# A four-batch vision-tower kernel: the recurrence of the next batch moves into the present FFN, with a smaller hidden layer buffer and two probability buffers

## The chip, the cores and the metric

One core of one Trainium2 chip runs the kernel. The time is that of the device, in microseconds (us), from one launch. Three runs of the kernel before took 1047.3, 1047.42 and 1045.87 us; the median is 1047.3. TensorE does matmuls and transposes into PSUM, VectorE (DVE) elementwise work, reductions and scans, ScalarE (ACT) activations and copies with a scale and a bias, GpSimd (POOL) small powers and indirect DMAs, and SyncE (SP) the plain DMAs. Each engine takes its own instructions strictly in order and waits on semaphores.

## The reference, cut to what matters

```python
h = tok(x)                                  # x: 4 batches of 1024 tokens, 256 channels
h = h + attn(layernorm(h))
h = h + ffn(layernorm(h))

def tok(x):      # per token: a tanh layer 256->128->1, softmax over an axis of length 1, weights times x
def attn(x):     # RWKV block
    xn = ln1(x); xk, xv, xr = mixes of xn and xn shifted by one token
    k, v, r = xk @ Wk.T, xv @ Wv.T, xr @ Wr.T
    # wkv: a running maximum pp and two first-order recurrences aa, bb along the 1024 tokens
    p = max(pp, u + k); y = (exp(pp-p)*aa + exp(u+k-p)*v) / (exp(pp-p)*bb + exp(u+k-p))
    x = x + (sigmoid(r) * y) @ Wo.T
    xn2 = ln2(x); xk2, xr2 = mixes
    return x + sigmoid(xr2 @ Wrf.T) * (relu(xk2 @ Wkf.T)**2 @ Wvf.T)    # hidden width 1024
def ffn(x):      # mixture of depths: the 512 of 1024 tokens with the largest gate attend
    gate = sigmoid(x @ Wg); idx = top_k(gate, 512); s = x[idx]
    o = softmax(16 heads of q k^T / 4) v @ Wo2
    return zeros; out[idx] = o * gate[idx]
```

## The kernel before, in words

There is one program of hand-written instruction lists, one per engine, with semaphores between them. Everything works on one batch of 1024 tokens at a time, as two blocks of 128 channels by 1024 tokens or as eight tiles of 128 tokens. The four batches run as a software pipeline: `LAPS` calls `iteration(b, a, c, n)` on each engine with `a = b-1`, `c = b-2` and `n = b+1` (or None), and a `tail` follows. In lap b:

- Batch b goes through its recurrence (`wkv`, steps 0 to 17 for each channel block d; three scans and 15 elementwise instructions of 128x1024 on VectorE per block, eight exponentials and logarithms on ScalarE), the output projection (`output`), the second norm (`norm2`), the FFN (`hidden`, `hidden_products`, `ffn_gate`), the router and the ranking of its tokens (`rank`), after which GpSimd scatters the kept rows into DRAM (`scatter`, eight indirect DMAs).
- Batch a, whose kept rows come back through `SEL`, gets queries, keys and values (`kept`, `query_key`, `own_values`, `stack`) and 32 tiles of scores whose row maxima VectorE takes (`query_scores`, `maxima`). The first two of its 16 attention steps come at the lap's end.
- Batch c does attention steps 2 to 15 (`attend`: per step TensorE makes two pairs of transposed scores in `key_scores`, ScalarE two exponentials in `exps`, TensorE the products with the values in `values`), while VectorE and ScalarE do the recurrence of b. Then come its sums, `head_output`, and a scatter-add to the output.
- Batch n gets its token weights, pooling, first norm and projections k, v, r in the second half of the lap.

PSUM is three banks (`banks`), two pairs of banks (`pairs`) and one bank `PO`. `Ring.claim` waits until the use of the same slot two or three uses back has been emptied: the pairs are shared, in program order, by turned inputs, the tanh layer, queries and keys, stacks, every score tile and every exponential. So score tile i waits for the maximum of tile i-2, and `key_scores` of a step waits for the exponentials of the step before. The order of the work is the order in which `iteration` is written on each engine; nothing reorders it at run time.

The exponentials of a step go to two of four probability buffers `SLOTS` (two in `PR`, one in `AT`, one in `SEL`). The hidden layer is made in halves of 512 tokens: ScalarE writes relu to `V2`, its square to `HID` (all of `VR`), 8 blocks of 128x512. Because `AT` and `SEL` are probability buffers, the kept rows of batch a are read into `SEL` only when all attention steps of c are done (line 364, wait on `values_done`).

Of the kernel before, what the change touches and what calls it, by code (L numbers as in the profile page):

```python
# [9 lines left out]
BF16 = mybir.dt.bfloat16  # L10
# [60 lines left out]
def vit_tower(nc, x, vectors, tok_w1, tok_b1, tok_w2, tok_b2, w_k, w_v, w_r, w_o,  # L71
# [3 lines left out]
    with ctx:  # L75
# [48 lines left out]
        with nc.sbuf_tensor("EQUAL", [P, NT, P], BF16) as EQUAL:  # L124
            pass
# [46 lines left out]
        with nc.sbuf_tensor("QHL", [P, 2, CH, CAP], F32R) as QHL:  # L172
# [4 lines left out]
        LG = EB[:, :, :].rearrange("p c t -> p (c t)")  # L177
        GT = [EE[:, :], PP[:, 1:T + 1]]
# [5 lines left out]
        VT = VR[:, 0, :, :].rearrange("p a t -> p (a t)").rearrange("p (t c) -> p t c", c=C)  # L184
        E1, E2 = MB[:, 0, :], MB[:, 1, :]
# [6 lines left out]
        SLOTS = [PR[:, 0, :, :], PR[:, 1, :, :], AT[:, :, :],  # L192
                 SEL[:, :, :].rearrange("p t c -> p (t c)").rearrange("p (i n) -> p i n", n=CAP)]

        MHL = OT[0:H // 2, 2:4, :].bitcast(F32R)

        RWIDE = [wide.rearrange("p (g t w) -> p g t w", g=2, t=KT) for wide in GT]

# [22 lines left out]
        s_pv = sem("values_done", 16)  # L221
# [67 lines left out]
        s_counted = sem("all_counted", 1)  # L289
# [22 lines left out]
        bank_emptied = {}  # L312
# [37 lines left out]
        def _(eng):  # L350
# [7 lines left out]
            def kept(a, c):  # L358

                eng.wait_ge(s_scat[0], upto(a, s_scat, 16 * NT))  # L360
                rows = kept_d.rearrange("(t p) c -> p t c", p=P)
                if c is not None:
                    eng.wait_ge(s_pv[0], upto(c, s_pv, 16))
                sp.dma_start(SEL[:, :, :], rows[:, :, 0:C]).then_inc(s_sel[0], 16)
                if c is not None:
                    eng.wait_ge(s_add[0], upto(c, s_add, 16 * KT))
                sp.dma_start(SELG[:, :, :], rows[:, :, C:C + 2]).then_inc(s_selg[0], 16)
# [18 lines left out]
            def iteration(b, a, c, n):  # L386
                if n is not None:
                    load_x(n)
                if a is not None:
                    kept(a, c)  # L390
                    max_rows(a, 0)
                store(b, 0)
                store(b, 1)
                if a is not None:
                    max_rows(a, 1)
# [9 lines left out]
            kept(B - 1, B - 2)  # L405
# [9 lines left out]
        def _(eng):  # L415
# [48 lines left out]
            def iteration(b, a, c, n):  # L464
# [4 lines left out]
                third_norm(b, 0)  # L469
                if n is not None:  # L470
                    first_norm(n)
                third_norm(b, 1)
# [19 lines left out]
        def _(eng):  # L492
# [49 lines left out]
            def rank_clear(b):  # L542

                eng.wait_ge(s_room[0], 3)
                eng.wait_ge(s_oT[0], upto(max(b - 1, 0), s_oT, 0))
                pe.matmul(PO[:, 0:NT], NONE[:, :], NONE[:, 0:NT], start=True, stop=False)

            def rank_counts(b, s):

                for t in range(NT):  # L550
                    if t == s:
                        eng.wait_ge(s_cnt[0], upto(b, s_cnt, 3 * s + 3))
                        pe.matmul(PO[:, t:t + 1], EQUAL[:, s, :], ONE[:, :], start=False, stop=False)
                    eng.wait_ge(s_cnt[0], upto(b, s_cnt, 3 * s + (1 if t <= s else 2)))
                    m = pe.matmul(PO[:, t:t + 1], ABOVE[:, s % 4, P * t:P * t + P], ONE[:, :],
# [3 lines left out]
                else:  # L559
                    m.then_inc(s_counted[0], 1)  # L560
# [1113 lines left out]
```

## Time and profile before

| | |
|---|---|
| median of three runs | 1047.3 us |
| the profiled execution | 1048.9 us, its span 1046.7 us |
| TensorE (PE) busy | 801.5 us, 77% of the span |
| VectorE (DVE) busy | 632.1 us, 60% |
| ScalarE (ACT) busy | 454.8 us, 43% |
| GpSimd (POOL) busy | 107.9 us, 10% |
| mean granted TensorE clock | 0.852 of full |

A row of a table of stretches gives the stretch in us from the span's start, its length, then for PE, PEld (weight loads), DVE, ACT and POOL the busy time with the number of instructions, the granted TensorE clock as a share of full, the share of the DMA engines and GB/s. A row of instructions in order of time gives start, duration of the group, engine, line, operation, output and inputs by name, shapes, count, and in brackets the idle time before it with what ended it. A row of groups gives shapes, count, busy time, mean ns of one, and idle time before with what ended it. L607 is line 607 of the kernel before.

### The profile page before, as it was taken

To read this page: it belongs to the slowest core of one execution; us is meant where nothing else is said; L and a number is where in the kernel's file an instruction comes from. 1 tells how busy PE (TensorE), PEld (TensorE's weight loads), DVE (VectorE), ACT (ScalarE), POOL (GpSimd) and SP (SyncE) were. 2 spreads that over 40 slices of the span, in tenths; PEclk is the share of its full clock that TensorE was granted. 3 is DMA by queue.
4 is the path that set the end of the run, shared out by engine and by line. 5 is a ranking of instruction groups with operands and counts; after the bars stand their busy time and mean duration, and the time that the engine had idled before them with its cause. 6 is when DMAs were issued, how large, how long until landed. Compare 5 with 4: busy or idle time off the path is not lost.

```text
span 1046.7 us, 9529 instructions
## 1 busy us (share of the span) xinstructions
PE 801.5 (77%) x3428; PEld 434.2 (41%) x3428; DVE 632.1 (60%) x1098; ACT 454.8 (43%) x575; POOL 107.9 (10%) x103
## 2 busy tenths in 40 slices
PE   4450699970499978966989888768889967896894
PEld 3220476630345636412646545313546453352223
DVE  1688706689755697886735778795726863108511
ACT  2143175243164432496356322694445315741381
POOL 0100001031000010320020010400020003020002
PEclk8585699985699999886999999977989996995588
DMA  8000000011000000100010000000010000010001
GB/s 286 0 0 1 0 1 21 20 51 30 0 1 1 1 23 23 49 13 1 21 21 1 23 1 24 18 3 0 21 21 1 23 23 22 21 21 2 1 4 20
DMA packets 19804, 21.23 MB, mean 20 GB/s; under 512 B 4269, under 2 KB 17319, under 8 KB 19504
## 3 DMA queue, kind: packets, MB, share of 16 engines
q1 hardware_dynamic: 15920, 16.42, 4.9%
q0 software_dynamic: 3840, 4.22, 2.4%
q8 instruction: 28, 0.46, 0.2%
q14 instruction: 16, 0.13, 0.0%
HBM read 11.96 MB, written 10.78 MB: 22 GB/s over the span
## 4 chain that ended last, share of the span: by engine, by line
PE 47%; DVE 27%; ACT 12%; issue 9%; DMA 1%; POOL 1%; SPq 0%; DVEq 0%; POOLq 0%; ACTq 0%
PE PA L607 8%; PE PA L619 8%; PE PA L573 6%; DVE NM L1474 5%; PE PA L584 3%; PE PO L712 3%; PE PA L597 3%; PE PC L743 2%; PE PC L640 2%; PE PC L675 2%; PE PC L695 2%; ACT PR L1030 2%; DVE XN L1324 2%; DVE STATS L1189 2%; PE PC L523 2%
## 5 line engine op out<-in xcount | busy, mean ns | idle before, releaser
L1474 DVE TENSOR_REDUCE NM<-PC 128x2 f32<-128x1024 f32 x128 | 151.3, 1218 | 129.3 <-PE PC L675 129.2
L607 PE MATMUL PA<-MA,WKF 128*128 128x512 f32 x256 | 132.0, 650 | 0.6 <-DVE MA L1392 0.6
L619 PE MATMUL PA<-WVF,VR 128*128 128x256 f32 x512 | 117.1, 385 | 0.0
L619 PEld LDWEIGHTS PA<-WVF,VR 128*128 128x128 f32 x512 | 96.9, 192 | 19.8 <-issue 7.5
L584 PE MATMUL PA<-WO,KB 128*128 128x256 f32 x128 | 36.7, 453 | 85.5 <-DVE KB L1352 85.5
L695 PE MATMUL PC<-QS,KS 64*128 64x512 f32 x256 | 68.9, 570 | 41.2 <-ACT PR L1030 18.9
L675 PE MATMUL PC<-KS,QS 64*128 64x512 f32 x256 | 70.1, 567 | 32.5 <-DVE NM L1474 20.9
L983 ACT ACTIVATE V<-PA 128x512 f32<-128x512 f32 x64 | 38.2, 597 | 90.4 <-PE PA L607 90.3
L422 POOL TENSOR_TENSOR RS<-VE,HALF 128x4 f32<-128x4 f32 x16 | 16.3, 1020 | 590.9 <-DVE VE L1417 348.1
L695 PEld LDWEIGHTS PC<-QS,KS 64*128 64x128 f32 x256 | 26.7, 220 | 116.3 <-ACT PR L1030 54.1
L1030 ACT ACTIVATE PR<-PC 128x1024 f32<-128x1024 f32 x64 | 62.3, 1029 | 27.9 <-PE PC L695 27.8
L607 PEld LDWEIGHTS PA<-MA,WKF 128*128 128x128 f32 x256 | 47.6, 201 | 55.4 <-issue 50.6
L584 PEld LDWEIGHTS PA<-WO,KB 128*128 128x128 f32 x128 | 28.9, 232 | 96.7 <-issue 51.3
L675 PEld LDWEIGHTS PC<-KS,QS 64*128 64x128 f32 x256 | 26.3, 213 | 93.1 <-DVE NM L1474 49.9
L418 POOL TENSOR_TENSOR HOLD<-HALF 128x1 f32<-128x1 f32 x25 | 17.3, 694 | 270.9 <-ACT EE L1046 195.6
L892 ACT ACTIVATE XN<-PA,VEC 128x512 f32<-128x512 f32 x32 | 23.7, 777 | 49.4 <-PE PA L506 49.0
L712 PE MATMUL PO<-PR,VV 128*32 128x512 f32 x256 | 43.1, 753 | 1.4 <-DVE RANK L1463 0.8
L436 POOL DMA_INDIRECT kept_d<-KBT,RANK x32 | 41.4, 1295 | 9.0 <-issue 9.0
L712 PE MATMUL PO<-AT,VV 128*32 128x512 f32 x128 | 40.5, 717 | 1.3 <-ACT SEL L1030 1.3
L985 ACT ACTIVATE VR<-V 128x512 f32<-128x512 f32 x64 | 40.3, 630 | 2.0
L712 PE MATMUL PO<-SEL,VV 128*32 128x512 f32 x128 | 40.5, 717 | 0.0
L920 ACT ACTIVATE VR<-PA 128x512 f32<-128x512 f32 x32 | 19.1, 597 | 49.0 <-PE PA L573 49.0
(179 smaller groups left out, 1386.5 us busy)
## 6 DMA issues: line engine op xcount, KB each, us to landing
HXS<-in_x SPq DMA_DIRECT2D x4, 1024.0 KB, 5.4
out_tokens<-XA SPq DMA_DIRECT2D x8, 512.0 KB, 3.0
SEL<-kept_d SPq DMA_DIRECT2D x4, 512.0 KB, 3.6
WKF<-in_w_kf SPq DMA_DIRECT2D x1, 1024.0 KB, 6.8
WVF<-in_w_vf SPq DMA_DIRECT2D x1, 1024.0 KB, 9.0
WK<-in_w_k SPq DMA_DIRECT2D x2, 256.0 KB, 6.5
WV<-in_w_v SPq DMA_DIRECT2D x2, 256.0 KB, 6.7
WO<-in_w_o SPq DMA_DIRECT2D x1, 512.0 KB, 9.8
```

The lines of the kernel that those rows point to most:

```text
L436: pool.indirect_dma_start(out=kept_d, out_offset=bass.IndirectOffsetOnAxis(ap=RANK[:, t:t + 1], axis=0), in_=KBT[:, t, :], in_offset=None, ...
L573: m = pe.matmul(dst, w[:, c, P * d:P * d + P], src[:, c, TQ * q:TQ * q + TQ], start=c == 0, stop=c == CH - 1)
L584: m = pe.matmul(dst[:, C * j:C * j + C], KB[:, d, P * t:P * t + P], WO[:, d, :], start=d == 0, stop=d == CH - 1)
L607: m = pe.matmul(dst, WKF[:, c, P * block:P * block + P], MA[:, c, TQ * q:TQ * q + TQ], start=c == 0, stop=c == CH - 1)
L619: m = pe.matmul(dst[:, C * j:C * j + C], HID[:, f, P * t:P * t + P], WVF[:, f, :], start=f == 0, stop=f == NF - 1)
L675: m = pe.matmul(dst[:, r, :], QS[64 * r:64 * r + 64, j, P * t:P * t + P], KS[64 * r:64 * r + 64, j, :], start=True, stop=True)
L695: m = pe.matmul(dst[:, i, :], KS[64 * i:64 * i + 64, j, P * t:P * t + P], QS[64 * i:64 * i + 64, j, :], start=True, stop=True)
L712: m = pe.matmul(PO[32 * i:32 * i + 32, :], VV[:, t, 4 * g + i, :], probs[:, i % 2, :], start=t == 0, stop=t == KT - 1, tile_position=(0, 3 ...
L983: act.activation(tmp, src, ACT.Relu).then_inc(s_relu[0], 1)
L985: act.activation(HID[:, f % NF, :], tmp, ACT.Square).then_inc(s_hid[0], 1)
L1030: act.activation(SLOTS[(2 * step + n) % 4], src, ACT.Exp, scale=0.25).then_inc(s_p[0], 1)
L1474: dve.tensor_reduce(NM[:, t, 2 * j:2 * j + 2], src, AX.X, ALU.max, negate=True).then_inc(s_nm[0], 1)
```

## The change

The recurrence of batch n, which was the head of lap n, is now spread over the second half of lap b = n-1: `recur` on VectorE and ScalarE between maxima, FFN and router. That of batch 0 stands ahead of the laps. Batch c has only its sums and `head_output` left in a lap; all 16 attention steps of a stand at the end of lap b. For that:

- `HID` holds a quarter (256 tokens) of the hidden layer, all 8 blocks in half of `VR`. `hidden` makes two blocks of 256 tokens per bank, so there are again 16 units, of twice as many matmuls at half the columns. ScalarE squares in place.
- v of the next batch goes to `AT` and `SEL`, r to the other half of `VR`. Batches 0 to 2 have therefore two probability buffers, `EARLY` in `PR`; batch 3 has four, `LATE` in `VR`.
- the gate of the FFN moves from `EE` and `PP` to `KBT`, `EQUAL` into `PP`, and the rank counts into a bank of the ring.
- `pooled`, `norm_tokens` and `residual` (8 instructions of 128x256 each) move from VectorE to ScalarE.
- `values` signals each half step; SP's loads and stores are reordered; on GpSimd the power of the first norm comes ahead of that of the third.

The diff, cut to its core:

```diff
-        HID = VR[:, :, :, :].rearrange("p a c t -> p (a c t)").rearrange("p (f t) -> p f t", t=TQ)
-        DXN, MIXK, MIXV, MIXR = MA, MB, EB, XN[:, :, 0:T]
+        GT = [KBT[:, 0:NT // 2, 0:C], KBT[:, NT // 2:NT, 0:C]]
+        HID = VR[:, 0, :, :].rearrange("p c t -> p (c t)").rearrange("p (f t) -> p f t", t=TQ // 2)
+        DXN, MIXK, MIXV, MIXR = VR[:, 1, :, :], MB, EB, XN[:, :, 0:T]
+        VV_IN = [AT[:, :, :].rearrange("p c t -> p (c t)"), SEL[:, :, :].rearrange("p t c -> p (t c)")]
+        R_IN = VR[:, 1, :, :]
+        EARLY = [PR[:, 0, :, :], PR[:, 1, :, :]]
+        LATE = [VR[:, i, c, :].rearrange("p (i n) -> p i n", n=CAP) for i in range(2) for c in range(CH)]
+        SLOTS = [EARLY, EARLY, EARLY, LATE]
...
+            def kept_rows(a):
                 eng.wait_ge(s_scat[0], upto(a, s_scat, 16 * NT))
-                if c is not None:
-                    eng.wait_ge(s_pv[0], upto(c, s_pv, 16))
+                if a + 1 < B:
+                    eng.wait_ge(s_nd[0], upto(a + 1, s_nd, 11))
...
             def exps(a, step):
+                back = len(SLOTS[a]) // 2
                 for n in range(2):
                     src = pairs.ready(eng, a, ("exp", 2 * step + n))
-                    if step > 1:
-                        eng.wait_ge(s_pv[0], upto(a, s_pv, step - 1))
+                    if step >= back:
+                        eng.wait_ge(s_pv[0], upto(a, s_pv, 2 * (step - back) + n + 1))
...
             # TensorE, iteration
-                if c is not None:
-                    attend(c, range(2, 16))
                 output(b)
                 if c is not None:
                     sums(c)
                 norm2(b, 0)
                 if c is not None:
                     inverse_sums(c)
                 norm2(b, 1)
+                if c is not None:
+                    head_output(c)
+                hidden(b, 0)
+                hidden(b, 1)
+                if a is not None:
+                    kept(a)
...
+                kv = banks.claim(eng, b, ("kv", 3))
+                hidden_products(b, 3, kv, 0)
+                attend(a, 6)
+                hidden_products(b, 3, kv, 1)
+                attend(a, *range(7, 14))
+                gate_rows(b)
+                counts = rank_clear(b)
+                for i in range(NT // 2):
+                    rank_counts(b, counts, 2 * i)
+                    rank_counts(b, counts, 2 * i + 1)
+                    if i < 2:
+                        attend(a, 14 + i)
...
             # VectorE, iteration
-                wkv(b, 0, range(6))
-                residual(b)
-                wkv(b, 0, range(7, 16))
...
+                    qk_low(a, 0)
                 ffn_gate(b, 0)
+                    qk_low(a, 1)
...
+                all_maxima(a, 20, 24)
+                recur(n, 0, 0, 1, 2, 3)
+                all_maxima(a, 24, 28)
+                recur(n, 0, 4, 5)
+                all_maxima(a, 28, 30)
+                recur(n, 0, 7)
+                all_maxima(a, 30, 32)
+                recur(n, 0, 8, 9)
...
+                gates(b)
+                recur(n, 1, 13, 14, 15)
+                recur(n, 1, 16)
+                rank(b, range(2))
+                recur(n, 1, 17)
+                rank(b, range(2, NT))
+                rank_out(b)
```

On VectorE, between the last score maxima and the FFN of lap 2, the changed kernel has these rows (NM is a maximum, L1542; PP, MB, EB, V and the scan results in XN belong to the recurrence of batch 3; OT is the low part of the maxima; KBT with PA the gated FFN product):

```order
L1542 TENSOR_REDUCE NM<-PC 128x2 x4
L1356 SCALAR_TENSOR_TENSOR PP<-DECN,KB 128x1024
L1362 SCALAR_TENSOR_TENSOR MB<-KB,VEC,PP 128x1024
L1366 TENSOR_SCALAR MB<-MB 128x1024
L1368 TENSOR_SCALAR MB<-MB 128x1024
L1542 TENSOR_REDUCE NM<-PC 128x2 x4
L1374 SCALAR_TENSOR_TENSOR EB<-PP,DECN 128x1024
L1377 TENSOR_TENSOR EB<-KB,PP 128x1024
L1542 TENSOR_REDUCE NM<-PC 128x2 x2
L1381 TENSOR_TENSOR V<-EB,AT 128x1024
L1542 TENSOR_REDUCE NM<-PC 128x2 x2
```

Where the kernel before has, on VectorE in that place, the maxima in one row and then the FFN:

```order
L1245 TENSOR_TENSOR SCR<-RSX 128x8
L1202 SCALAR_TENSOR_TENSOR SHN<-MVX,SCR 128x8
L1202 SCALAR_TENSOR_TENSOR SHR<-MVX,RSX 128x8
L1197 TENSOR_SCALAR KB<-HXS,SCR,SHN 128x256 x8
L1474 TENSOR_REDUCE NM<-PC 128x2 x7
L1406 TENSOR_TENSOR PP<-PP,PA 128x512
```

The scores whose maxima these are now stand behind recurrence steps. On ScalarE at the end of lap 1 or 2 the changed kernel has (PR exponentials, ZE the exponential of the router's gate, EB Ln and Exp of the recurrence's quotient, EE<-PC the gate rows, XA the residual):

```order
L1080 ACTIVATE PR<-PC 128x1024 x2
L1035 ACTIVATE ZE<-ZC 128x8
L1080 ACTIVATE PR<-PC 128x1024 x6
L1088 ACTIVATE OT<-PO 128x512
L989 ACTIVATE EB<-EB 128x1024
L1080 ACTIVATE PR<-PC 128x1024 x2
L1041 ACTIVATE EE<-PC 128x1024
L992 ACTIVATE EB<-EB 128x1024
L1080 ACTIVATE PR<-PC 128x1024 x4
L1088 ACTIVATE OT<-PO 128x512
L911 ACTIVATE XA<-HXS,SHR,RSX 128x256 x8
```

The attention's exponentials, the gate, the ranking's rows and the recurrence's quotient now share one queue. On GpSimd, the scatter of the kept rows (both halves) is now followed at once by the two powers of the next lap's second norm:

```order
L424 TENSOR_TENSOR HOLD<-HALF 128x1
L442 DMA kept_d<-KBT,RANK 512x258 x4
L424 TENSOR_TENSOR HOLD<-HALF 128x1
L442 DMA kept_d<-KBT,RANK 512x258 x4
L428 TENSOR_TENSOR RS<-VE,HALF 128x4 x2
```

These rows stand in the same order before; what moved is the work of the other engines between the ranking and the norm, the recurrence, which is no longer there.

## Rows read from the trace of the kernel before

**Rows 1.** The page's chain that ended last, by engine.

```profile
PE 47%; DVE 27%; ACT 12%; issue 9%; DMA 1%; POOL 1%; SPq 0%; DVEq 0%; POOLq 0%; ACTq 0%
```

**Rows 2.** Stretches: the laps from output projection to output projection, and parts.

```profile
core 0: us, PE busy (x) PEld busy (x) DVE busy (x) ACT busy (x) POOL busy (x), PEclk, DMA share, GB/s
108.17:276.65 168.48, 115.56 (x457) 73.51 (x457) 112.98 (x233) 66.56 (x89) 21.61 (x15) 0.80 0.06 19
276.65:494.20 217.55, 185.02 (x783) 94.87 (x783) 153.70 (x268) 110.23 (x138) 20.34 (x15) 0.90 0.04 13
494.20:723.80 229.60, 194.11 (x862) 104.36 (x858) 157.79 (x274) 113.08 (x143) 26.75 (x23) 0.92 0.06 13
723.80:907.00 183.20, 160.55 (x755) 90.79 (x753) 91.61 (x176) 80.37 (x105) 19.61 (x22) 0.91 0.07 16
...
435.80:494.20 58.40, 39.85 (x184) 10.55 (x178) 46.54 (x43) 44.90 (x50) 13.21 (x10) 0.76 0.03 10
...
541.70:630.00 88.30, 79.05 (x304) 45.33 (x304) 58.59 (x111) 36.20 (x50) 5.45 (x3) 0.98 0.05 10
...
630.75:665.90 35.15, 32.66 (x173) 19.51 (x173) 28.09 (x68) 12.51 (x19) 1.01 (x1) 0.95 0.06 18
...
108.17:126.16 17.99, 13.31 (x47) 9.92 (x47) 11.38 (x38) 2.91 (x4) 2.02 (x2) 0.69 0.00 0
```

**Rows 3.** TensorE groups by line, between 494.20 and 665.90 us.

```profile
L607 PE MATMUL PA<-MA,WKF 128*128 128x512 f32 x64 | 32.8, 637 | 0.0
L619 PE MATMUL PA<-WVF,VR 128*128 128x256 f32 x128 | 30.2, 393 | 0.0
...
L597 PE MATMUL PA<-WRF,MB 128*128 128x256 f32 x32 | 8.0, 393 | 0.0
...
L743 PE MATMUL PC<-WO,OT 128*128 128x256 f32 x32 | 7.2, 383 | 1.1 <-ACT QS L1013 1.1
...
L640 PE MATMUL PC<-AT,WK 128*128 128x512 f32 x8 | 3.6, 593 | 0.0
```

**Rows 4.** VectorE in order of time, in lap 2.

```profile
489.78 1.22 DVE L1352 TENSOR_TENSOR KB<-V,EB 128x1024 f32<-128x1024 f32 x1 [1.12 <-ACT EB L946]
...
542.22 1.23 DVE L1474 TENSOR_REDUCE NM<-PC 128x2 f32<-128x1024 f32 x1 [14.01 <-PE PC L675]
...
576.40 3.51 DVE L1474 TENSOR_REDUCE NM<-PC 128x2 f32<-128x1024 f32 x3
...
613.96 2.68 DVE L1197 TENSOR_SCALAR KB<-HXS,SCR,SHN 128x256 f32<-128x256 f32 x8
...
633.99 2.36 DVE L1263 TENSOR_TENSOR MA<-XN 128x1024 f32<-128x1024 f32 x2 [1.11 <-ACT XN L892]
636.27 2.48 DVE L1206 SCALAR_TENSOR_TENSOR MB<-MA,VEC,XN 128x1024 f32<-128x1024 f32 x2
```

**Rows 5.** Attention with nothing beside it: the stretch, then TensorE and ScalarE.

```profile
881.79:906.30 24.51, 22.74 (x146) 6.45 (x144) 0.00 (x0) 23.96 (x28) 4.34 (x6) 1.00 0.04 14
...
890.08 1.07 PE L712 MATMUL PO<-PR,VV 128*32 128x512 f32 x8
891.08 0.49 PE L695 MATMUL PC<-QS,KS 64*128 64x512 f32 x2
...
897.89 1.02 ACT L1030 ACTIVATE AT<-PC 128x1024 f32<-128x1024 f32 x1 [0.18 <-PE PC L695]
898.81 1.02 ACT L1030 ACTIVATE SEL<-PC 128x1024 f32<-128x1024 f32 x1
```

**Rows 6.** The scatters of batches 1 and 3, and the second norm's power.

```profile
435.64:451.20 15.56, 10.73 (x40) 3.25 (x40) 11.78 (x17) 9.17 (x12) 13.37 (x10) 0.83 0.09 32
876.32:887.30 10.98, 10.52 (x58) 2.61 (x58) 0.00 (x0) 7.91 (x10) 8.34 (x10) 0.79 0.13 42
...
501.21 1.04 POOL L422 TENSOR_TENSOR RS<-VE,HALF 128x4 f32<-128x4 f32 x1 [50.03 <-DVE VE L1366]
```

**Rows 7.** TensorE's key scores after a wait and 6 us later; the ranking.

```profile
452.01 1.71 PE L695 MATMUL PC<-QS,KS 64*128 64x512 f32 x4 [5.22 <-ACT AT L1030]
458.18 0.74 PE L695 MATMUL PC<-QS,KS 64*128 64x512 f32 x4
...
657.03:665.90 8.87, 8.01 (x91) 4.38 (x89) 8.57 (x26) 5.06 (x7) 0.00 (x0) 1.00 0.01 2
```

More of the change, by code:

```diff
@@ L793, in iteration @@
+                if n is not None:
+                    energies(n)
+                some_scores(a, 0, 2)
+                hidden(b, 5)
                 if a is not None:
                     stack(a, 2)
-                for f in range(3, 8):
-                    some_scores(a, 3 * (f - 3) // 2, 3 * (f - 2) // 2)
-                    hidden(b, f)
-                    if a is not None and f == 3:
-                        stack(a, 3)
-                some_scores(a, 7, 8)
-                for i in range(4):
-                    ffn_gate(b, i)
-                    some_scores(a, 8 + i, 9 + i)
@@ new lines, in iteration @@
+                hidden(b, 7)
+                some_scores(a, 6, 8)
+                kv = banks.claim(eng, b, ("kv", 1))
+                hidden_products(b, 1, kv, 0)
+                some_scores(a, 8, 10)
+                hidden_products(b, 1, kv, 1)
+                some_scores(a, 10, 12)
+                if n is not None:
+                    norm(n)
+                for u in range(8, 11):
+                    hidden(b, u)
+                    some_scores(a, 12 + 2 * (u - 8), 14 + 2 * (u - 8))
@@ new lines, in iteration @@
+                for i, key in enumerate("kvr"):
+                    if n is not None:
+                        project(n, key, range(2))
+                    some_scores(a, 20 + 4 * i, 22 + 4 * i)
+                    if n is not None:
+                        project(n, key, range(2, 4))
+                    some_scores(a, 22 + 4 * i, 24 + 4 * i)
+                kv = banks.claim(eng, b, ("kv", 2))
+                hidden_products(b, 2, kv, 0)
+                attend(a, 0)
+                hidden_products(b, 2, kv, 1)
@@ L848, in tail @@
+            def tail(c, a):
+                sums(c)
+                inverse_sums(c)
+                head_output(c)
                 kept(a)
@@ L868, in tail @@
                 values(a, 4)
-                attend(a, range(6, 16))
-                finish(a)
+                attend(a, *range(6, 16))
+                values(a, NG * KT - 1)
+                sums(a)
+                inverse_sums(a)
+                head_output(a)
             eng.wait_ge(s_w0[0], FIRST_LOADED)
@@ L1144, in tail @@
+                some_exps(a, 14, 15)
+                if a is not None:
+                    heads_out(a, NG - 1)
+                if n is not None:
+                    residual(n)
+            def tail(c, a):
+                attention_out(c)
                 kept(a)
```

568 lines of the change are left out of this document (293 added, 275 removed).

## The prediction

> **What bounds the kernel now.** I read the chain that ended last first, since it says which engines pass the end on: TensorE has 47% of it, VectorE 27%, ScalarE 12% [rows 1]. So no engine bounds alone, and the laps have to be read one by one. The second view is the table of stretches [rows 2]. From output projection to output projection the laps take 168.5, 217.6, 229.6 and 183.2 us; ahead of them lie 108.2, behind them 1046.7 - 907.0 = 139.7 us. In lap 2 the reader is to compare two stretches: the recurrence with attention steps 2 to 15 beside it (435.8 to 494.2) is 58.4 us long with TensorE busy 39.9 at a clock of 0.76, while VectorE is busy 46.5; in 541.7 to 630.0 (the scores) TensorE is busy 79.1 of 88.3 at 0.98, VectorE only 58.6. The change wants to lay the one over the other. Third, VectorE in order of time [rows 4]: the recurrence's last product at 489.78 starts the output projection, and the first maximum comes at 542.22, 48 us behind the projection's start at 494.2.
>
> A first look promises much: a lap holds some 184 us of TensorE work at the full clock (194.1 busy, less 0.24 of the 39.9 that ran at 0.76 [rows 2]) and 150 us of VectorE work (157.8 less the three moved groups, 2.7 + 2.7 + 2.3). But both engines now have to be full at the same time, through a ring of two pairs. So I walk through the lap in four stretches, each by its own limit. t is counted from the start of the output projection.
>
> **Lap 2, first stretch, to the head output.** The recurrence stood between the ranking and the output projection and hid the scatter. Its eight indirect DMAs hold GpSimd 15.6 us with VectorE busy beside it, 11.0 with VectorE idle [rows 6]. Now the ranks come some 1 us before the projection, and the next instructions of GpSimd's queue are the second norm's powers, 1.04 us. Before, the first of these started at 501.21, that is t = 7.0. Now it can start at -1 + 11 to 15.6; VectorE has little to do there (it waits for the projection and the residual), so I take 11.3 + 1 = 12.3 and 1 us for the wake, t = 13.3. The Trainium skill, "SBUF — State Buffer", section "Who interferes with whom", says that copies and tensor_scalar operations of VectorE can lock GpSimd out of descriptor writing, while reductions do not; by that 11 is the end to take here, and the two rows agree in direction. From there the old order follows: stats, inverse sums, second half of the norm, first mix (9.9 us) and normalise (2.4): t = 25.5. TensorE has 14 us of work in it.
>
> **Second stretch, to the first score.** TensorE now has, ahead of the first score: head output 7.2, gate 8.0, five of 16 hidden units 5 x 2.05 = 10.3, one of four product banks 7.6, own values, queries and keys 3 x 3.6 = 10.8 [rows 3], and five short groups of the same list (tokens turned, tanh layer, energies, kept, two stacks), some 11. That is 55. Two waits come in. `kept` needs a pair that ScalarE empties only behind two hidden units: 2.3 us. And the second half of `turn_x` needs the pair of the keys, which `qk_low(a, 1)` empties; that stands on VectorE behind `ffn_gate(b, 0)`, which needs three ScalarE pieces queued behind `query_key`: 5.7 us. Sum 63, so the first maximum comes at t = 88 instead of 48.
>
> **Third stretch, to the last maximum.** VectorE bounds it. Of the 58.6 us in the old stretch, 2.3 (pooling products), 2.7 (first norm [rows 4]), 2.5 (gate) and 2.1 (first FFN bank) are gone or earlier, 0.8 of the last maximum comes to it, and four mixes 2.36 + 3 x 2.48 = 9.8 [rows 4] and seven recurrence steps, 8.5, are put in: 68. The waits: until the twelfth score, stacks, hidden units, pooling on ScalarE and maxima hand each other the two pairs, and one maximum costs 1.16 us (3.51 for three [rows 4]) while TensorE needs two hand-overs; I count 14. Sum 82, t = 170.5. In this stretch TensorE has 60 us of work, so it isn't the limit. A stretch without these waits is the low end, 68.
>
> **Fourth stretch, to the next output projection.** VectorE: the recurrence is 46.5 - 2.7 (residual) + 0.4 = 44.2 us, less 8.5 done leaves 35.7; FFN, router, gates and ranking are 28.1 - 9.8 (mixes) = 18.3 [rows 2]. Sum 54. TensorE has 57 of its own: two product banks, four hidden units, 16 attention steps of 2.04 each (24.5 us for 12 [rows 5]). With two probability buffers a step is a closed loop: second key score 0.49, half the values 0.53, two exponentials 0.92 + 1.02, hand-over 0.2 [rows 5], 3.2 us where none but attention runs, seven steps here. What is new in the queues: Ln and Exp of the quotient wait behind hidden units and exponentials on ScalarE (2.5 + 3.6 + 2.8 us of VectorE), the maxima's second transposition (2.9), the gate's exponential stops the attention behind it until the router is done, and the ranking's rows come only behind step 13 (2). The ranking itself, 8.9 [rows 7], ends the lap. Waits of VectorE 15, last values 1: 71 by VectorE's chain, 60 if all waits but the ranking's vanish. One slow-clock stretch behind the 5.7 us wait: key scores took 1.71 instead of 0.74 behind a wait of 5.22 [rows 7]; 1.5 us.
>
> Lap 2: 25.5 + 63 + 82 + 71 + 1.5 = 243 instead of 229.6.
>
> **The other laps.** Lap 1 has no batch c, so no head output (7.2), no wait of `kept` and an earlier first hidden unit (3.5): 243 - 13 = 230 instead of 217.6. Lap 0 has no scores. Its first stretch is 18.0 [rows 2]; then twelve hidden units, gate, two product banks, the chain over pooling, power and norm, and the projection of k, 64 us of TensorE with waits, t = 82; from there VectorE's 44.2 + 18.3 and some 11 of waits: 155.5 instead of 168.5. Lap 3 has no batch n: 25.5, then 63 less turning, tanh, energies and their wait (13) = 50, then VectorE's 46 with 9.5 of waits, then TensorE's chain: two product banks and four hidden units 21.5, seven steps beside them 14, seven at 3.2 = 22, gate rows 2, ranking 8.9, values 1 = 69. Lap 3: 200 instead of 183.2; before, its attention stood behind the ranking at 2.04 a step. The start loses 1 us (pooling beside its statistics) and gains 0.5 (residual ahead of two exponentials): 107.9. The tail keeps its order and its four buffers: 139.7; its kept rows come 16 us behind the ranking, when `head_output` ends.
>
> Moves at no cost: 256 columns instead of 512 per hidden matmul, since a 256-column product takes 30.2 / 128 = 0.236 us in a row of its like, two of them 0.47, and a 512-column one 32.8 / 64 = 0.51 [rows 3] (were the narrow ones a tenth dearer, 4 x 32.8 x 0.1 = 13 us over the kernel; not more, since their rows of before already carry their weight loads); the eight-tile groups on ScalarE, about 3 us each, the residual's being hidden by the projection's first bank but for 1.5.
>
> Sum: 107.9 + 155.5 + 230 + 243 + 200 + 139.7 = 1076. The profiled execution lay 2.2 over its span and the median 1.6 under it: **1077 us**, 2.8% slower. Its own range, each wait taken at half or at one and a half, is 1054 to 1096.
>
> **Rivals.**
> - *Half of the added waits don't come.* For it: in the old score stretch TensorE was busy 79.1 of 88.3 us in such a mixture [rows 2], and my waits are counted one by one. Against it: most follow from a fixed order in two slots. Lap 2 loses 19, lap 1 19, lap 3 12, lap 0 8: 1018 us, **faster**. Chance 0.16. All of them away (206, 193, 175 and 140): 962, chance 0.03.
> - *TensorE's clock falls in the new waits.* It decides when TensorE stands still for some us several times a lap, in the fourth stretch. The recurrence stretch, TensorE busy 68%, was granted 0.76 [rows 2]; the new fourth stretch has it busy 80%. At 0.76 the TensorE parts of its chain, some 25 us a lap, grow by a third: 8 us in each of three laps, 1101 us, slower still. Chance 0.25. The Trainium skill, "TensorE: Matmul & The Clock Gate", section "HAM oscillation — how this bites in real kernels", says that a wait inside each turn of a loop can put the array at its low rate again every time; that is this rival, and rows 7 show one such case.
> - *The change does not hide the recurrence but delays it*: were the fourth stretch's loop through `gate_exp` and the pairs longer than VectorE's chain, maxima and recurrence would simply follow each other, each lap as before plus the scatter's 5 us: 1047 + 3 x 5 - 13 (lap 0) = 1049, no change within what can be told. Chance 0.04.
>
> **How the numbers follow.** Forecast 0.52, low clock 0.25, half the waits 0.16, none 0.03, as long as before 0.04. A measurement of this kernel can tell 0.2%, some 2 us. Faster: 0.16 + 0.03 + 0.01 = 0.20; same 0.03; slower 0.77. The range goes from inside the half-waits case, 1022, to the low-clock case, 1104.
>
> **What would show it.** In the profile after: the first second-norm power at t = 12 to 13 behind the scatter; `turn_x` split by some 6 us of idle ended by VectorE; the first maximum at t = 88 and the last at 170 in lap 2; VectorE over 90% busy in the 50 us ahead of the last maximum; attention steps 3.2 us apart in the end of lap 3; laps of 155, 230, 243 and 200 us. Wrong it is if VectorE goes through the fourth stretch with under 8 us of waits, or if a lap with scores takes under 225.

## The result and the profile after

The changed kernel took **1112.5 us** (median of 4 runs, 1111.8 to 1113.2) against 1047.4 us before: ratio 1.0624, 95% interval 1.0606 to 1.0642. The direction was forecast, the size was not: 1077 us was forecast, and the range ended at 1104. The profiled execution took 1112.4 us, its span is 1110.6.

The page of the kernel after; first the busy times and the granted clock in 40 slices, then the chain by engine:

```profile
PE 831.6 (75%) x3684; PEld 504.1 (45%) x3684; DVE 600.4 (54%) x1002; ACT 499.0 (45%) x671; POOL 95.2 (9%) x103
...
PEclk9675899965788899957988899957897879896599
...
PE 36%; issue 30%; DVE 18%; ACT 9%; POOL 4%; DMA 1%; SPq 0%; DVEq 0%; POOLq 0%; ACTq 0%
```

In the chain "issue" went from 9% [rows 1] to 30%: time in which the engine on the path waited for nothing the profile shows, so the chain names the path here less well than the stretches do. The table of stretches, laps from output projection to output projection as in [rows 2], then lap 2 cut at the first and the last maximum:

```profile
108.16:266.65 158.49, 115.33 (x520) 86.63 (x520) 105.65 (x208) 77.07 (x113) 7.84 (x5) 0.84 0.04 14
266.65:510.94 244.29, 199.48 (x859) 117.08 (x859) 145.82 (x245) 118.16 (x154) 18.12 (x18) 0.82 0.05 14
510.94:763.48 252.54, 206.50 (x923) 124.47 (x922) 149.25 (x250) 124.03 (x167) 23.38 (x24) 0.85 0.05 12
...
763.48:974.84 211.36, 170.29 (x820) 108.01 (x818) 90.39 (x176) 85.65 (x113) 19.07 (x22) 0.87 0.06 13
...
510.94:600.50 89.56, 72.93 (x326) 56.58 (x324) 28.58 (x65) 39.42 (x55) 15.78 (x18) 0.92 0.09 18
600.50:682.90 82.40, 67.86 (x234) 38.03 (x235) 66.41 (x102) 36.26 (x56) 3.94 (x2) 0.88 0.02 8
682.90:763.48 80.58, 65.71 (x365) 29.86 (x364) 54.26 (x87) 48.36 (x56) 3.66 (x4) 0.75 0.03 9
```

| us | forecast | measured | miss |
|---|---|---|---|
| start | 107.9 | 108.2 | +0.3 |
| lap 0 | 155.5 | 158.5 | +3.0 |
| lap 1 | 230 | 244.3 | +14.3 |
| lap 2 | 243 | 252.5 | +9.5 |
| lap 3 | 200 | 211.4 | +11.4 |
| tail | 139.7 | 135.8 | -3.9 |

Lap 2 agrees up to the last maximum: first maximum at t = 89.6 (forecast 88), last one ended at t = 172.0 (170.5). Nearly all of its miss lies in the last row, 80.6 us instead of 72.5 (71, and 1.5 for the clock). VectorE has there the 54.3 us of work that were forecast (54), but 26.3 us of waits instead of 15. The granted clock is 0.75. The tail is not cut at the same event on both sides: [rows 2] end lap 3 at 907.00, while the sums of the last batch, which start at 974.84 here, start at 908.99 in the kernel before. Some 2 us of the tail's miss are that cut.

TensorE in that stretch, in order of time (in brackets the wait before and what ended it):

```profile
718.77 0.50 PE L698 MATMUL PC<-QS,KS 64*128 64x512 f32 x2 [2.92 <-ACT PR L1080]
...
723.43 1.71 PE L698 MATMUL PC<-QS,KS 64*128 64x512 f32 x4 [1.17 <-ACT PR L1080]
725.07 1.93 PE L713 MATMUL PO<-PR,VV 128*32 128x512 f32 x8
728.17 1.71 PE L698 MATMUL PC<-QS,KS 64*128 64x512 f32 x4 [1.17 <-ACT PR L1080]
729.81 1.94 PE L713 MATMUL PO<-PR,VV 128*32 128x512 f32 x8
```

The attention steps with nothing beside them come 4.74 us apart. Key scores take 1.71 us and values 1.93, where [rows 5, 7] have 0.74 and 1.07. (One of the six turns, from 737.65 on, ran at the full clock and took 3.7 us; the next was slow again.) The same loop in lap 3, where TensorE came into it at its full clock:

```profile
937.70 0.50 PE L698 MATMUL PC<-QS,KS 64*128 64x512 f32 x2 [1.26 <-ACT PR L1080]
...
941.20 0.50 PE L698 MATMUL PC<-QS,KS 64*128 64x512 f32 x2 [1.17 <-ACT PR L1080]
942.11 0.51 PE L698 MATMUL PC<-QS,KS 64*128 64x512 f32 x2 [0.41 <-ACT PR L1080]
942.60 1.07 PE L713 MATMUL PO<-PR,VV 128*32 128x512 f32 x8
944.84 0.50 PE L698 MATMUL PC<-QS,KS 64*128 64x512 f32 x2 [1.17 <-ACT PR L1080]
```

3.6 us a step, not the 3.2 of the forecast. What waits for it on VectorE at the end of lap 2 is the recurrence's quotient, the ranking's rows and the ranks:

```profile
743.69 1.23 DVE L1415 SCALAR_TENSOR_TENSOR EB<-VR,EB 128x1024 f32<-128x1024 f32 x1 [6.95 <-ACT EB L989]
749.16 0.29 DVE L1518 TENSOR_SCALAR ABOVE<-EE,GC 128x128 bf16<-128x128 f32 x1 [4.25 <-ACT EE L1041]
760.63 0.17 DVE L1531 CAST RANK<-PA 128x8 uint32<-128x8 f32 x1 [1.93 <-PE PA L561]
```

The quotient's Ln (L989) stands on ScalarE behind the exponentials of step 12 (2.8 had been forecast), and the gate's rows come behind step 13 (2.0 forecast). A slow attention loop so becomes idle time of VectorE, which ends the lap.

### The profile page after: what moved, and what is told of

Same layout as the page of the kernel before. It is cut to its first block, busy times and chain, and to the rows that moved or that the text cites. A ratio compares the mean times of both kernels' runs of the same rounds, so it can differ in the third digit from the quotient of the medians.

```text
span 1110.6 us, 10009 instructions
## 1 busy us (share of the span) xinstructions
PE 831.6 (75%) x3684; PEld 504.1 (45%) x3684; DVE 600.4 (54%) x1002; ACT 499.0 (45%) x671; POOL 95.2 (9%) x103
## 4 chain that ended last, share of the span: by engine, by line
PE 36%; issue 30%; DVE 18%; ACT 9%; POOL 4%; DMA 1%; SPq 0%; DVEq 0%; POOLq 0%; ACTq 0%
PE PA L616 8%; PE PA L624 6%; DVE NM L1542 5%; PE PA L579 3%; PE PC L643 2%; PE PA L603 2%; POOL kept_d L442 2%; PE PC L746 2%; PE PO L713 2%; DVE STATS L1269 2%; PE PC L678 2%; PE PC L529 1%; PE PA L653 1%; PE PC L698 1%; POOL RS L428 1%
## 5 line engine op out<-in xcount | busy, mean ns | idle before, releaser
L1542 DVE TENSOR_REDUCE NM<-PC 128x2 f32<-128x1024 f32 x128 | 149.2, 1215 | 75.5 <-PE PC L678 75.4
L616 PE MATMUL PA<-MA,WKF 128*128 128x256 f32 x512 | 146.9, 444 | 1.3 <-DVE MA L1458 1.3
L1080 ACT ACTIVATE PR<-PC 128x1024 f32<-128x1024 f32 x96 | 93.0, 1021 | 100.3 <-PE PO L713 71.4
L616 PEld LDWEIGHTS PA<-MA,WKF 128*128 128x128 f32 x512 | 109.7, 222 | 38.8 <-issue 18.0
L624 PE MATMUL PA<-WVF,VR 128*128 128x256 f32 x512 | 122.8, 397 | 1.4 <-ACT VR L1031 1.4
L1029 ACT ACTIVATE VR<-PA 128x512 f32<-128x512 f32 x64 | 38.3, 598 | 128.1 <-PE PA L616 128.1
L713 PE MATMUL PO<-PR,VV 128*32 128x512 f32 x384 | 69.8, 779 | 0.4 <-ACT PR L1080 0.2
L590 PEld LDWEIGHTS PA<-WO,KB 128*128 128x128 f32 x128 | 27.3, 219 | 51.0 <-issue 24.8
L1031 ACT ACTIVATE VR<-VR 128x512 f32<-128x512 f32 x64 | 40.3, 630 | 2.0
L1463 DVE SCALAR_TENSOR_TENSOR KBT<-EB,KBT 128x1024 f32<-128x1024 f32 x8 | 9.8, 1226 | 56.9 <-ACT KBT L1017 56.9
L1080 ACT ACTIVATE VR<-PC 128x1024 f32<-128x1024 f32 x32 | 30.9, 1033 | 20.5 <-PE PC L698 20.3
L746 PE MATMUL PC<-WO,OT 128*128 128x256 f32 x128 | 31.7, 410 | 8.3 <-DVE OT L1568 8.3
```

Of the source, the lines that this page charges most:

```text
L590: m = pe.matmul(dst[:, C * j:C * j + C], KB[:, d, P * t:P * t + P], WO[:, d, :], start=d == 0, stop=d == CH - 1)
L616: m = pe.matmul(dst[:, C * i:C * i + C], WKF[:, c, P * f:P * f + P], MA[:, c, at:at + TQ // 2], start=c == 0, stop=c == CH - 1)
L624: m = pe.matmul(dst[:, C * j:C * j + C], HID[:, f, P * j:P * j + P], WVF[:, f, :], start=f == 0, stop=f == NF - 1)
L713: m = pe.matmul(PO[32 * i:32 * i + 32, :], VV[:, t, 4 * g + i, :], SLOTS[a][n % len(SLOTS[a])][:, i % 2, :], start=t == 0, stop=t == KT - ...
L746: m = pe.matmul(dst[:, 0, C * i:C * i + C], OT[:, g, P * t:P * t + P], WO2[:, g, :], start=g == 0, stop=g == NG - 1)
L1029: act.activation(own, src.rearrange("p (f t) -> p f t", f=2), ACT.Relu).then_inc(s_relu[0], 1)
```

## The experiments

Theory: the miss is the closed loop of two probability buffers, partly its length at the full clock, partly the low clock in it. Rivals: the fixed order on VectorE and ScalarE; a cost of the narrow matmuls; a cost of the ScalarE groups. "Fourth stretch" is from the last maximum to the next output projection. Batch and lap numbers are as above.

**Four buffers from step 7** (e1_four_buffers), in the changed kernel:

```diff
+        FOUR = EARLY + LATE[0:2]        # VR's hidden half, free behind the last product bank
-  SLOTS[a][n % len(SLOTS[a])]
+  slot(a, n)                            # pieces 14 and up of batches 0 to 2: FOUR[(n - 14) % 4]
```

> The changed kernel, with four probability buffers instead of two from attention step 7 on (the two more lie in the hidden layer's half of VR, which is free once the last product bank is done). Theory 1 (the miss is the closed loop of two buffers, and TensorE's low clock inside it: 4.74 us a step in laps 1 and 2, 3.58 in lap 3): the seven steps come 2.0 us apart at the full clock, the ends of laps 1 and 2 lose 12 us each (then VectorE's own chain is late), lap 3 loses 11: 1076 us. Theory 2 (the order on ScalarE and VectorE sets the fourth stretch, the attention only fills it): under 7 us a lap, over 1091 us.

Measured 1086.5 us (1085.4 to 1087.1), 26 less than the change. Lap 2's fourth stretch:

```profile
677.30:748.90 71.60, 60.04 (x364) 28.50 (x362) 54.23 (x85) 48.17 (x56) 2.87 (x3) 0.82 0.03 9
```

71.6 us: the 71 of the forecast, to be had only with the buffers that the change took away. The same VectorE work, 17.4 us of waits. Laps 1 and 3 fall to 235.4 and 200.5 (forecast 230 and 200). Lap 2 falls to 245.9, only 7 less, as its first maximum came 2.5 us later in this run. The expectation had 36: the six steps 8 to 13 go from 27.3 us (718.77 to the gate rows at 746.10) to 21.5, not to some 12, since one of them waits 4.3 us for ScalarE, whose next instruction waits for the router; and VectorE's own chain is late after 9.

**Filler** (e2_filler), which splits the loop's cost into clock and length:

```diff
-                attend(a, *range(7, 14))
+                for step in range(7, 14):
+                    attend(a, step)
+                    for i in range(2):
+                        pe.matmul(counts[:, C:2 * C], IDN[:, :], WVF[:, i, :], start=True, stop=True)
```

> The changed kernel, with two products of 256 columns (some 1.0 us, written to unused columns of the bank that the rank counts take later, read by nobody) behind the values of each of the steps 7 to 13. It separates the clock from the length of the loop. Theory 1 (TensorE falls to its low clock in the loop's own waits): it stays high, the steps come 3.6 us apart in all laps instead of 4.74, laps 1 and 2 lose 8 us each by the steps and 2 by the key scores and values beside the ranking: 1092 us. Theory 2 (the clock does not depend on these waits, or does not matter): steps at 4.7 or more, 1112 us or slower.

Measured 1104.0 us (1103.4 to 1104.6), 8.5 less than the change: more products, less time. The fourth stretch of lap 2, the start of its step 8 and one later step:

```profile
680.20:756.23 76.03, 67.72 (x392) 33.49 (x391) 54.26 (x87) 48.26 (x56) 3.66 (x4) 0.87 0.03 9
...
716.05 0.51 PE L697 MATMUL PC<-QS,KS 64*128 64x512 f32 x2 [1.85 <-ACT PR L1084]
...
725.17 0.50 PE L697 MATMUL PC<-QS,KS 64*128 64x512 f32 x2
726.09 0.49 PE L697 MATMUL PC<-QS,KS 64*128 64x512 f32 x2 [0.41 <-ACT PR L1084]
726.51 1.07 PE L712 MATMUL PO<-PR,VV 128*32 128x512 f32 x8
727.51 1.13 PE L854 MATMUL PA<-WVF,IDN 128*128 128x256 f32 x4
```

The clock comes back after two slow steps, and from there the steps are 3.6 to 3.7 us apart. 76.0 stands halfway between 80.6 and 71.6: of the 9 us that two buffers cost the stretch, the restored clock gives back 4.5. That is a lower bound for the low clock, since two steps are still slow and the added products take time of their own; the rest goes with the loop's length. The expectation of 20 in all was too high, since it took each step's gain as a gain of the lap.

**Halves interleaved** (e3_halves), from step 7 on, batches 0 to 2:

```diff
-                        key_scores(a, step)
-                        values(a, step - 1)
+                        for h in range(2):
+                            key_scores(a, step, (h,))
+                            values(a, step - 1, (h,))
```

> The changed kernel, with the halves of a step interleaved from step 7 on in the early batches: first key score, first half of the values, second key score, second half of the values, instead of both key scores and then all values. Two buffers still. The first exponential then no longer waits for the second key score. But two column groups at a time use the array half as well as four. Theory 1 (the loop's serial length costs): 2.8 us a step, TensorE busy through and at its full clock: laps 1 and 2 lose 13 us each, lap 3 loses 5: 1081 us. Theory 2 (values in halves cost as much as the shorter loop gains): 3.6 to 4.7 us a step, 1105 us or more.

Measured 1102.6 us (1100.4 to 1106.8), 10 less. TensorE:

```profile
724.76 0.50 PE L698 MATMUL PC<-QS,KS 64*128 64x512 f32 x2
725.19 1.05 PE L713 MATMUL PO<-PR,VV 128*32 128x512 f32 x4
726.17 0.50 PE L698 MATMUL PC<-QS,KS 64*128 64x512 f32 x2
726.61 1.05 PE L713 MATMUL PO<-PR,VV 128*32 128x512 f32 x4
```

Two of the four column groups (x4) take 1.05 us, all four (x8) take 1.07: half the values costs what all of them cost. The step is 2.8 us, as theory 1 had it. Laps 1 and 2 took 236.9 and 245.7, some 7 us less each, not 13, for the same reason as above. Lap 3 and the tail came out 3 longer together (350.3 after 347.1), 5 shorter had been expected. The tail, whose order is untouched, took 6 us more here in the profiled run (142.0 after 135.8): its 466 products were busy 106.2 us instead of 100.2, at a granted clock of 0.75 instead of 0.80. Why the clock was lower there is not known.

**Keys' low part first** (e4_key_low_first), on VectorE:

```diff
                     qk_low(a, 0)
+                    qk_low(a, 1)
                 ffn_gate(b, 0)
-                if a is not None:
-                    qk_low(a, 1)
```

> The changed kernel, with the keys' low part (qk_low(a, 1)) ahead of the first gate operation on VectorE. The wait of 5.76 us in the middle of turning the next batch's tokens goes. Theory 1 (the second stretch is TensorE's chain, this wait is on it): 5 us in each of laps 1 and 2, none in lap 3 (it turns no tokens): 1102 us. Theory 2 (VectorE, saturated in the third stretch, absorbs it): within 2 us of 1112.

Measured 1103.0 us (1100.4 to 1108.7), 9.6 less. Laps 1 and 2 took 238.7 and 245.6, 5.6 and 7 less. The forecast wait was on the path, with about its forecast price.

**Two buffers in the kernel before** (e5_before_two), the one part alone:

```diff
-        SLOTS = [PR[:, 0, :, :], PR[:, 1, :, :], AT[:, :, :], SEL[...]]
+        SLOTS = [TWO, TWO, TWO, TWO + [AT[:, :, :], SEL[...]]]      # TWO: the two halves of PR
```

> The kernel before, with two probability buffers for batches 0 to 2 (batch 3 keeps four), nothing else of the change. Theory 1 (the closed loop of two buffers is the larger part of the loss): the fourteen steps of batch 2 in lap 3, 2.04 us each with four, take 3.6 each at the full clock (+22) or 4.7 at the low one (+38), and the steps beside the recurrence in laps 2 and 3, now 4.2 us apart, some 12 us more in each: 1093 us, at most 1110. Theory 2 (the loop hurts only in the changed order, where ScalarE's other work stands inside it): under 1070 us.

Measured 1122.5 us (1111.9 to 1126.6), 75 above the kernel before: this part alone costs more than the whole change. Batch 2 in lap 3, the stretch and two steps:

```profile
940.00:985.00 45.00, 31.94 (x114) 7.20 (x112) 0.00 (x0) 19.98 (x22) 0.00 (x0) 0.50 0.00 0
...
951.04 1.71 PE L696 MATMUL PC<-QS,KS 64*128 64x512 f32 x4 [1.17 <-ACT PR L1034]
952.68 1.93 PE L714 MATMUL PO<-PR,VV 128*32 128x512 f32 x8
955.79 1.71 PE L696 MATMUL PC<-QS,KS 64*128 64x512 f32 x4 [1.17 <-ACT PR L1034]
```

45 us at a granted clock of 0.50, the lower of the two levels (1.2 GHz), with waits of only 1.17 us in each turn of 4.74. Neither theory expected so much: lap 3 alone took 40 us more than before. So the closed loop costs by itself, whatever the order around it.

**Hidden matmuls of 256 columns in the kernel before** (e7_before_256):

```diff
+                for h in range(2):
+                    at = TQ * q + C * h
-                    m = pe.matmul(dst, WKF[:, c, ...], MA[:, c, TQ * q:TQ * q + TQ], ...)
+                    m = pe.matmul(dst[:, C * h:C * h + C], WKF[:, c, ...], MA[:, c, at:at + C], ...)
```

> The kernel before, with each hidden unit's matmuls cut into two of 256 columns (twice as many instructions, the same products, the same banks), nothing else of the change. Theory 1 (a narrow matmul costs half a wide one): 1047 us, within 2. Theory 2 (a tenth dearer): on TensorE's path in all four laps, 1055 to 1060 us.

Measured 1046.4 us (1041.7 to 1049.1), ratio 0.9991, interval 0.9973 to 1.0010. The group of hidden matmuls, of the kernel before and of this one:

```profile
L607 PE MATMUL PA<-MA,WKF 128*128 128x512 f32 x256 | 132.0, 650 | 0.6 <-DVE MA L1392 0.6
```

```profile
L609 PE MATMUL PA<-MA,WKF 128*128 128x256 f32 x512 | 132.0, 408 | 0.6 <-DVE MA L1394 0.6
```

The same 132.0 us. In the changed kernel this group takes 146.9; the 15 us are not the width. Many of its units run there at the low clock, 3.6 to 3.8 us for eight products instead of 1.99, at a granted clock of 0.50 to 0.54, as the first of these two in lap 3:

```profile
850.10 3.78 PE L616 MATMUL PA<-MA,WKF 128*128 128x256 f32 x8
...
864.00 1.99 PE L616 MATMUL PA<-MA,WKF 128*128 128x256 f32 x8
```

**ScalarE groups.** Undone in the changed kernel (e8_vector_again), on ScalarE and, for the residual, VectorE:

```diff
-                    pooled(n)
-                    norm_tokens(n)
-                    residual(n)
...
                 rank_out(b)
+                    residual(n)             # eight tensor_scalar on VectorE, the others likewise
```

> The changed kernel, with pooling products, first norm and residual back on VectorE (the residual behind the ranks, 2.7 us of VectorE in front of the output projection's first bank, which needs 3 us anyway). Theory 1 (from the first maximum on VectorE's chain sets laps 1 and 2, so 2.3 + 2.7 us of VectorE there cost all, and the residual gains 1.5 at each lap's start): + 3.5 us in each of laps 1 and 2, nothing in lap 3: 1118 us. Theory 2 (the groups of eight on ScalarE hold up stack(a, 2), the ReLUs and the first add by as much as they relieve VectorE): within 3 us of 1112.5.

Measured 1113.0 us (1112.2 to 1114.6): nothing. Theory 2. Then in the kernel before, all three on ScalarE (e6_before_scalar), the residual alone (e11_before_residual), and the other two alone (e12_before_groups):

```diff
 # ScalarE, e12; VectorE's tensor_scalar loops of the two groups are left out
                     energies(n)
+                    pooled(n)
...
+                    norm_tokens(n)
                     act.preload_act_table_set("natural_log_exp_and_others")
```

> The kernel before, with the pooling products, the first norm and the residual scaled on ScalarE (the residual ahead of heads_out at the recurrence's end), nothing else of the change. Theory 1 (VectorE has slack in the score stretch, and ScalarE in the recurrence is as full as VectorE): within 4 us of 1047. Theory 2 (VectorE's recurrence chain ends each lap): 2.7 us less in each of four laps, 1037 us. Theory 3 (the groups of eight on ScalarE, 3.3 and 4.0 us, hold up the ReLUs and exponentials behind them): 3 us more a lap, 1058 us.

Measured 1033.6 us (1032.2 to 1042.7), ratio 0.991, interval 0.9875 to 0.9946.

> The kernel before, with the residual alone on ScalarE (pooling and first norm stay on VectorE). It splits the 13 us that the three groups gained together. Theory 1 (the residual stood in the recurrence, whose end starts every output projection): 2.5 us in each of four laps, 1037 us. Theory 2 (it is the two groups in the score stretch that bring the ranking forward, 5 us in lap 1): 1043 to 1047 us.

Measured 1045.5 us (1040.2 to 1049.9), ratio 0.9987, interval 0.9958 to 1.0015: no change.

> The kernel before, with the pooling products and the first norm on ScalarE and the residual left on VectorE. With all three groups the kernel took 1033.6 us, with the residual alone 1045.5. Theory 1 (the gain is that VectorE's maxima and router come forward in the score stretch, which brings the ranking forward): 1035 us. Theory 2 (the gain needs all three, as the recurrence behind has to become shorter too): 1041 to 1044 us.

Measured **1032.9 us** (1032.1 to 1033.6), ratio **0.9866**, interval 0.9850 to 0.9883, faster than both kernels. So the gain lies with the pooling products and the first norm. In the trace of e12 the ranks of lap 1 come earlier than before; the row of the kernel before, then that of e12:

```profile
435.39 0.17 DVE L1463 CAST RANK<-PO 128x8 uint32<-128x8 f32 x1 [0.60 <-PE PO L555]
```

```profile
431.59 0.17 DVE L1488 CAST RANK<-PO 128x8 uint32<-128x8 f32 x1 [0.30 <-PE PO L555]
```

3.8 us earlier, of which 0.9 was had in the prologue. In the profiled runs (spans 1046.7 and 1031.4), laps 1, 2 and 3, counted from the projection's first product, are 3.7, 4.2 and 5.6 us shorter. The expectation of "within 4 us" was wrong: I had read from [rows 2] that TensorE bounds the score stretch, 79.1 busy of 88.3, and taken VectorE's 5 us there for slack.

**Both edits of the order** (e9_four_key):

> The changed kernel, with both edits: four buffers from step 7 on, and the keys' low part ahead of the first gate operation. Theory 1 (they act at different places of the lap and add up): 1112.5 - 26 - 9.6 = 1077 us. Theory 2 (with the attention short, VectorE's chain from the maxima on is the only limit, and an earlier second stretch is worth the same whole 5 us a lap, but the buffers' gain is partly its clock): 1082 to 1086 us.

Measured 1077.6 us (1076.3 to 1078.2), the sum to within 1 us. It happens to be the time that was forecast for the change.

**The second stretch in a new order** (e10_early), on top of e9: on TensorE

```diff
                 norm2(b, 0)
+                kept(a); own_values(a, 0); own_values(a, 1)
                 inverse_sums(c); norm2(b, 1)
+                query_key(a, 0); query_key(a, 1)
                 head_output(c)
                 hidden(b, 0); hidden(b, 1)
+                stack(a, 0); ffn_gate(b, 0); stack(a, 1); ffn_gate(b, 1); some_scores(a, 0, 2)
...
+                turn_x(n); hidden(b, 2); some_scores(a, 6, 8); hidden(b, 3); tanh_layer(n)
+                some_scores(a, 8, 10); stack(a, 2); kv = banks.claim(eng, b, ("kv", 0))
```

and the other two engines to match.

> Both edits of before (four buffers from step 7, keys' low part first) and a new order of the second stretch: kept rows, own values, queries and keys ahead of the head output, stacks and the first ten scores between the gate's products and the hidden units, the first product bank behind them. No work is added or left out. VectorE had 9.5 us of work in the 64 us ahead of the first score. Theory 1 (the end of a lap is VectorE's chain from the first maximum on, so maxima that come earlier shorten it): some ten maxima, 12 us, leave the saturated stretch in each of laps 1 and 2, and 8 us in lap 3: 1045 us. Theory 2 (TensorE's own 190 us and its waits for two pairs set the lap, the idle time only moves): 1070 us or more.

Measured 1050.8 us (1048.5 to 1052.2), 27 less than e9, 62 less than the change, still 0.4% above the kernel before (interval 1.0022 to 1.0052). The first maximum of lap 2 and the stretch from there to the last:

```profile
543.51 2.36 DVE L1556 TENSOR_REDUCE NM<-PC 128x2 f32<-128x1024 f32 x2 [14.98 <-PE PC L688]
...
543.50:654.30 110.80, 93.24 (x352) 55.69 (x351) 71.34 (x110) 56.45 (x81) 3.94 (x2) 0.91 0.02 6
```

The first maximum is at t = 48.8 instead of 89.6 (86.1 in e9), the last ends at 159.6 instead of 172 (168.0 in e9). Now TensorE fills this stretch (93.2 of 110.8) and VectorE doesn't (71.3). Theory 1 holds only in part: e10 gains 8 us on e9 in lap 2 and 1.5 in lap 1, where it had 12 in each. In lap 3, which has no recurrence, it was 19 (202.4 to 183.7), where it had 8.

## Why the prediction missed, step by step

- **First stretch.** Right in mechanism, too dear. The ranks came 2.6 us before the projection (scatter from 508.34), not 1, and the first power at t = 8.2 instead of 12.3:

```profile
508.34 0.19 POOL L424 TENSOR_TENSOR HOLD<-HALF 128x1 f32<-128x1 f32 x1 [33.54 <-DVE RANK L1531]
...
519.17 1.06 POOL L428 TENSOR_TENSOR RS<-VE,HALF 128x4 f32<-128x4 f32 x1
```

 From 508.34 to 519.17 are 10.8 us, the lower end of [rows 6]. The head output started at t = 20.9, not 25.5.
- **Second stretch.** Both waits came as forecast, 2.1 us before `kept` (2.3) and

```profile
574.47 1.97 PE L520 MATMUL PC<-IDN,HXS 128*128 128x128 f32 x8 [5.76 <-DVE KHL L1536]
```

 in the turning of the tokens (5.7). What the first stretch gave was lost again. The head output took 8.7 us (7.2 before). TensorE had the first scores ready at t = 85.8, but on VectorE pooling stands ahead of their maximum and waits 8.9 us for TensorE and 3.5 for ScalarE, so the first maximum starts 3.9 us later. This wait the forecast did not have. In lap 1 the stretch was taken too short: first maximum at t = 81.3 instead of 75. The wait in `turn_x` is as long there, 16 hidden matmuls took 6.25 us instead of 4.0, and the same 3.9 us behind pooling follow.
- **Third stretch.** 82.4 us, forecast 82; VectorE 66.4 busy (68) and 16 of waits (14), and busy 47.0 of the 50 us ahead of the last maximum, as forecast. In lap 3 this stretch was missed. Lap 3 cut as lap 2 was:

```profile
763.48:837.76 74.28, 63.58 (x278) 49.59 (x276) 27.57 (x60) 33.23 (x48) 15.79 (x18) 0.91 0.11 21
837.76:900.52 62.76, 46.85 (x174) 28.24 (x173) 44.19 (x59) 13.64 (x20) 1.04 (x1) 0.77 0.03 10
900.52:974.84 74.32, 59.85 (x372) 30.18 (x370) 18.64 (x58) 38.78 (x46) 2.23 (x3) 0.91 0.03 8
```

 75.5, 55.5 and 69 had been forecast. In the middle row VectorE waits 18.6 us where 9.5 were counted, 16.7 of them for TensorE's scores, and TensorE's granted clock is 0.77 there: 7.3 of lap 3's miss of 11.4 lie ahead of the two-buffer loop.
- **Fourth stretch.** This is the step that failed. It took 80.6, 80.6 and 74.3 us in laps 1 to 3, where 72.5, 72.5 (71 and 1.5 for the clock) and 69 were forecast: 21.5 of the 35 us. Three terms were too small. *The loop:* "half the values 0.53" was read as half of 1.07 in [rows 5]; half the values takes 1.05 (e3). With it the prediction's own sum is 0.49 + 1.05 + 0.92 + 1.02 + 0.2 = 3.7; the step of lap 3 is 3.6. The kernel before shows the reason already, as products on different column groups start together there:

```profile
908.00 0.62 PE L712 MATMUL PO<-AT,VV 128*32 128x512 f32 x2 [0.62 <-ACT SEL L1030]
908.01 0.62 PE L712 MATMUL PO<-SEL,VV 128*32 128x512 f32 x2
```

 *The clock:* the forecast took the full clock, but for 1.5 us. In laps 1 and 2 all turns of the loop but one in each lap ran at the low one. *The queue behind the loop:* the 15 us of waits on VectorE were meant to hold this loop and became 26, the quotient's 2.8 becoming 6.95 and the gate rows' 2 becoming 4.25. In lap 3 the steps 7 to 13 took 24.5 us (forecast 22), and from the gate rows to the end, with two steps beside the ranking, it was 15.6 (forecast 11.9, and 11.9 in e1). With four buffers the stretch of lap 2 is 71.6 us, and e1 is faster by 9 us in lap 1, 7 in lap 2 and 11 in lap 3. These 26 us are the whole price of two buffers from step 7 on, not the part of it that the forecast missed, since the forecast had counted 3.2 us for each step already. (The forecast's own terms, 54 + 15 + 1, give 70, not 71.)
- **Lap 0 and the tail** were off by +3.0 and -3.9 and nearly cancel, which is luck; 2 of the 3.9 are the cut at 907.00.
- **Moves at no cost.** The narrow matmuls cost nothing (e7, in the old order), and neither do the ScalarE groups in the new one (e8). That such a group could gain 14 us in the old order (e12) was not considered.
- **The rivals.** The low clock was given 0.25 and 1101 us. It came true, but it is only part: lifting it gives back 8.5 us (e2). The rest is the loop's length, the second stretch in lap 1 and the third in lap 3. The price had been worked out from TensorE's share of the stretch (0.76 instead of 1). In the closed loop no other work fills in, and the step goes from 3.6 to 4.74 us with the clock. The Trainium skill, "TensorE: Matmul & The Clock Gate", section "HAM oscillation — how this bites in real kernels", says that a wait in each turn of a loop can send the array back to its low rate. The trace agrees in part: with a wait of 1.17 us in each turn lap 3 stayed at the full clock (and waited 0.41 more) and lap 2 at the low one, but for one turn. What differs is the way in: 2.92 us of waiting before step 8 in lap 2, 1.85 in e2, where the clock fell too, and 1.26 in lap 3. No run changed this wait alone, so it is not shown to be the cause. "Half of the waits don't come" and "delayed" are refuted: laps 1 to 3 took 244, 253 and 211 us, where the first gives 211, 224 and 188 and the second 223, 235 and 188. The sign "a lap with scores under 225" can only have been meant for laps 1 and 2, as the forecast itself has 200 for lap 3.

What e1 still has over the forecast, 5.4 us in lap 1 and 2.9 in lap 2, lies in the second stretch: its first maxima come at t = 81.4 and 92.2. What stays open is how much of VectorE's doubled waits in the third stretch of lap 3 is the clock, lap 0's 3 us, and the clock in the tail of e3. A version with the reordered second stretch and more of the order adapted to it was not tried beyond e10.

## What to carry to other kernels

Before buffers are taken from a producer and consumer loop between two engines, write down one turn of the loop with what runs concurrently counted whole, at both clocks, and ask what else is queued behind it on the engines that wait. When work is moved under other work, ask when the engine that will bound the joint stretch gets its first input: here VectorE had 28.6 us of work in 89.6 and then 66.4 in 82.4. And slack read from the busiest engine of a stretch may be none: here, taking 5 us from VectorE where TensorE was 90% busy gave 1.3%.

## What the runs showed of the hardware

- The same loop of TensorE and ScalarE ran at either clock. In lap 3 it stayed at the full clock for six steps, with waits of 1.17 and 0.41 us in turns of 3.6; in e5 it ran at a granted clock of 0.50 for 45 us, with one wait of 1.17 us in turns of 4.74. With some 1.1 us of idle products a turn the clock was back after two steps and stayed to the loop's end (e2, lap 2), and the kernel became 8.5 us faster by adding work.
- Four matmuls of 32 columns each, on the four column groups, take 1.07 us for 512 columns of input, two of them 1.05 (e3).
- 512 f32 matmuls of 256 columns were busy as long as 256 of 512 columns: 132.0 us either way (e7).
